# A one-core decoder layer: expert steps of the later blocks one weight load later, and a new order of work on every engine

**Profiler page.** How to read it: one execution, slowest core, us unless ns; L and a number is a source line. 1 busy time by engine, 2 the same in 40 slices (tenths; PEclk the granted TensorE clock), 3 DMA queues, 4 the chain that set the end, 5 groups by cost and what they waited for, 6 DMA issues and landing times. The chain is left out here.

```text
span 435.9 us, 7122 instructions
## 1 busy us (share of the span) xinstructions
PE 415.6 (95%) x2601; PEld 356.2 (82%) x2601; DVE 265.3 (61%) x660; ACT 243.1 (56%) x402; POOL 178.1 (41%) x161
## 2 busy tenths in 40 slices
PE   2989999899999999899999999999999999999996
PEld 1856578678788788788898898898898998989996
DVE  4868779978699977967766548332424432443324
ACT  3787984699468994779456345232334323333321
POOL 1222634154704624231921743443253346426353
PEclk9999999999999999999999999999999999999999
DMA  7705030102100220010110200010020012104102
GB/s 263 271 2 169 0 125 23 48 26 72 45 7 2 72 74 2 0 26 1 29 45 2 74 0 2 21 47 5 2 73 2 2 49 71 27 2 133 61 0 74
DMA packets 11666, 21.20 MB, mean 49 GB/s; under 512 B 1264, under 2 KB 6128, under 8 KB 11632
## 3 DMA queue, kind: packets, MB, share of 16 engines
q1 hardware_dynamic: 11344, 20.75, 14.6%
q10 hardware_dynamic: 288, 0.01, 0.0%
HBM read 18.65 MB, written 2.10 MB: 48 GB/s over the span
## 5 line engine op out<-in xcount | busy, mean ns | idle before, releaser
L1130 PE MATMUL bank<-x3t_parts,w_hi 128*128 128x512 f32 (+1 forms) x640 | 167.4, 351 | 0.0
L435 POOL TENSOR_TENSOR h_lo<-h_raw,h_hi 128x512 fp32r<-128x512 f32 x64 | 82.8, 1301 | 158.9 <-ACT h_hi L765 158.8
L1130 PEld LDWEIGHTS bank<-x3t_parts,w_hi 128*128 128x128 f32 x640 | 110.4, 189 | 15.3 <-issue 1.3
L1130 PE MATMUL bank<-x3t_parts,w_lo 128*128 128x512 f32 (+1 forms) x320 | 111.3, 348 | 0.0
L1800 DVE TENSOR_TENSOR h_raw<-bank,h_raw 128x512 f32<-128x512 f32 x64 | 44.0, 688 | 91.0 <-ACT h_raw L761 74.3
L761 ACT ACTIVATE h_raw<-bank 128x512 f32<-128x512 f32 x64 | 37.9, 598 | 80.6 <-PE bank L1130 80.5
L1130 PE MATMUL bank<-w_hi,h_hi 128*128 128x256 f32 x256 | 73.9, 289 | 1.4 <-POOL h_lo L435 1.0
L1130 PE MATMUL bank<-w_hi,h_lo 128*128 128x256 f32 x256 | 72.3, 282 | 0.0
L1130 PE MATMUL bank<-w_lo,h_hi 128*128 128x256 f32 x256 | 71.9, 281 | 0.0
L1811 DVE SCALAR_TENSOR_TENSOR x_all<-bank,combine,x_all 128x256 f32<-128x256 f32 x128 | 55.5, 478 | 22.7 <-PE bank L1130 22.4
L1130 PEld LDWEIGHTS bank<-x3t_parts,w_lo 128*128 128x128 f32 x320 | 60.6, 189 | 7.8
(11 more groups left out here) (145 smaller groups left out, 607.8 us busy)
## 6 DMA issues: line engine op xcount, KB each, us to landing
w_raw<-w_experts SPq DMA_DIRECT2D x14, 512.0 KB, 3.6
w_raw<-w_experts SPq DMA_DIRECT2D x14, 256.0 KB, 2.9
out<-x_all SPq DMA_DIRECT2D x8, 256.0 KB, 3.3
x_all<-x SPq DMA_DIRECT2D x1, 1792.0 KB, 11.3
ctx_in<-ctx_t SPq DMA_DIRECT2D x3, 512.0 KB, 5.0
h_raw<-ctx_t SPq DMA_DIRECT2D x2, 512.0 KB, 6.3
ctx_in<-ctx_t SPq DMA_DIRECT2D x3, 256.0 KB, 3.1
w_raw<-w_xy SPq DMA_DIRECT2D x2, 256.0 KB, 4.3
```

The source lines that it names most:

```text
L435: pool.tensor_tensor(hidden(h_lo, n, f), hidden(h_raw, n, f), hidden(h_hi, n, f).bitcast(F32), ALU.subtract).then_inc(hlo_done.sem, 1)
L1130: last = pe.matmul(dst, p(k), q(k), start=(n == 0), stop=(n == 3 * C - 1))
```

**Old kernel.**

| | before |
|---|---|
| median of 3 runs | 437.96 us (437.79 to 438.03) |
| the profiled execution | 437.69 us |
| its span in the profile | 435.9 us |
| TensorE matmul busy | 415.6 us (95%), 2601 matmuls |
| VectorE busy | 265.3 us (61%) |
| ScalarE busy | 243.1 us (56%) |
| GpSimd busy | 178.1 us (41%) |
| DMA moved | 21.20 MB |

**Computes.**

```python
x = x + attn(layernorm(x), W_xy, ig_w, ig_b, ag_w, ag_b, a_param, conv_w, conv_b, W_resid)
#   xr, y = split(x @ W_xy.T); xc = causal conv of 4 taps; gates = sigmoid(block-diagonal(xc))
#   h = scan of a*h + multiplier*xc*gate; out = (gelu(y) * h) @ W_resid.T
x = x + xattn(layernorm(x), ctx, wq, wk, wv, wo)
#   softmax(q k / 16) v over the 64 cached rows of ctx and the 64 new rows of the sequence
x = x + ffn(layernorm(x), Wg, Wu, Wd, Wr, temperature)
#   weights(x) by sigmoid(x @ Wr / T); out = sum over e of weights[e] * ((silu(x @ Wg[e]) * (x @ Wu[e])) @ Wd[e])
```

**Modification.** Five things change. The list of loads becomes 15 long instead of 14, and blocks 2 to 4 join one load later (the number of steps stays 40). The last step whose down product shares banks moves from 8 to 16. The transposed x3 of block 0 is split into hi and lo straight from the PSUM banks, by ScalarE and VectorE, where GpSimd did both halves from SBUF; the router of block 0 waits for that split. The second tile of x comes in on ScalarE's DMA queue. The call lists of all five engines are in a new order; the start of each and the middle of TensorE's list are shown.

```diff
+SPLIT_FROM_BANKS = 1
 LOADS = ((0, (0,)),
          (1, (0,)),
          (2, (0,)),
          (3, (0, 1)),
-         (4, (0, 1, 2)),
+         (4, (0, 1)),
          (5, (0, 1, 2)),
-         (6, (0, 1, 2, 3, 4)),
+         (6, (0, 1, 2)),
          (7, (0, 1, 2, 3, 4)),
          (0, (1, 2, 3, 4)),
          (1, (1, 2, 3, 4)),
          (2, (1, 2, 3, 4)),
          (3, (2, 3, 4)),
-         (4, (3, 4)),
-         (5, (3, 4)))
+         (4, (2, 3, 4)),
+         (5, (3, 4)),
+         (6, (3, 4)))
-    (2, (('v', 2),)), (5, (('v', 3),)), (7, (('v', 4),))
+    (3, (('v', 2),)), (7, (('v', 3),)), (10, (('v', 4),))
-    EARLY = 8
+    EARLY = 16
-        split3 = tally("x3_split", 2 * C)
+        split3 = tally("x3_split", [C if b < SPLIT_FROM_BANKS else 2 * C for b in range(NB)])
+        x3_hi = tally("x3_hi", C)
# SyncE
-            for t in range(TILES[0]):
-                sp_eng.dma_start(x_all[:, t, :], x_tiles[:, t, :]).then_inc(s_x0[t], 16)
+            sp_eng.dma_start(x_all[:, 0, :], x_tiles[:, 0, :]).then_inc(s_x0[0], 16)
# ScalarE
+            for t in range(1, TILES[0]):
+                act.dma_start(x_all[:, t, :], x_tiles[:, t, :]).then_inc(s_x0[t], 16)
             act.dma_start(vec[:], channel_vecs).then_inc(s_vec, 16)
             act.dma_start(temp[:], temperature.partition_broadcast(P)).then_inc(s_vec, 16)
+            def round_t3(b, c):
+                at = P * START[b]
+                act.wait_ge(t_done[2].sem, t_done[2].at(b, c + 1))
+                act.activation(x3t_hi[:, c, at:at + WIDTH[b]], pS[c][:, 0:WIDTH[b]], ACT.Copy).then_inc(x3_hi.sem, 1)
+            round_w_xy(0)
+            for c in range(2):
+                take_t1(0, c)
             softplus_exp()
-            for c in range(2):
-                round_w_xy(c)
-            for c in range(2):
-                take_t1(0, c)
+            round_w_xy(1)
# TensorE
                 pe.wait_ge(t_taken[2].sem, t_taken[2].at(b, C))
+                if b < SPLIT_FROM_BANKS:
+                    pe.wait_ge(split3.sem, split3.all(b))
...
-            attend(3)
-            for c in range(2):
-                half_of_gate_up(8, c)
-            for c in range(2):
-                y(4, c)
-            half_of_gate_up(9, 0)
             t3(3)
-            half_of_gate_up(9, 1)
-            resid(4, 0)
+            for c in range(2):
+                half_of_gate_up(11, c)
             router(3)
-            down(8)
+            half_of_gate_up(12, 0)
             logits_transpose(3)
...
-            for c in range(2):
-                half_of_gate_up(14, c)
+            half_of_gate_up(15, 0)
+            down(14)
+            half_of_gate_up(15, 1)
             t3(4)
-            down(13)
+            half_of_gate_up(16, 0)
             router(4)
+            down(15)
+            half_of_gate_up(16, 1)
             logits_transpose(4)
# VectorE
+            def rest_of_t3(b, c):
+                cols = slice(P * START[b], P * START[b] + WIDTH[b])
+
+                dve.wait_ge(x3_hi.sem, x3_hi.at(b, c + 1))
+                dve.wait_ge(t_taken[2].sem, t_taken[2].at(b, c + 1))
+                dve.tensor_tensor(x3t_lo[:, c, cols], pS[c][:, 0:WIDTH[b]], x3t_hi[:, c, cols].bitcast(F32), ALU.subtract)\
+                    .then_inc(split3.sem, 1)
-            softplus_argument()
             ln_statistics(0, 0)
             normalize(0, 0)
+            rest_of_w_xy(0)
+            for c in range(2):
+                rest_of_t1(0, c)
+            softplus_argument()
             decay_argument()
-            for c in range(2):
-                rest_of_t1(0, c)
-            for c in range(2):
-                rest_of_w_xy(c)
-            decay_series()
```

More of the change, by code:

```diff
@@ L490, in _ @@
             expert_lo(4, 2)
-            for c in range(2):
-                expert_lo(5, c)
-            for c in range(2):
-                input_gate(3, c)
+            inverse_deviation(1, 2)
+            input_gate(3, 0)
+            expert_lo(5, 0)
+            input_gate(3, 1)
+            expert_lo(5, 1)
+            inverse_deviation(0, 4)
+            expert_lo(5, 2)
+            for c in range(2):
+                rest_of_h(6, c)
+            expert_lo(6, 0)
+            rest_of_h(7, 0)
+            inverse_deviation(1, 3)
+            expert_lo(6, 1)
+            expert_lo(6, 2)
             inverse_deviation(2, 2)
@@ L555, in _ @@
             for c in range(2):
[L556 to L560, removed]
+                rest_of_h(24, c)
+            rest_of_h(25, 0)
             for c in range(2):
                 rest_of_h(26, c)
[L563 to L569, removed]
             expert_lo(10, 2)
@@ L572, in _ @@
                 expert_lo(11, c)
+            for c in range(2):
+                rest_of_h(27, c)
+            for c in range(2):
+                rest_of_h(28, c)
+            rest_of_h(29, 0)
+            rest_of_h(30, 0)
             expert_lo(11, 2)
+            rest_of_h(30, 1)
             for c in range(2):
-                rest_of_h(30, c)
+                expert_lo(12, c)
             for c in range(2):
                 rest_of_h(31, c)
+            expert_lo(12, 2)
             rest_of_h(32, 0)
@@ L581, in _ @@
             for c in range(2):
[L582 to L585, removed]
+                expert_lo(13, c)
+            rest_of_h(34, 0)
+            expert_lo(13, 2)
+            rest_of_h(34, 1)
             rest_of_h(35, 0)
@@ L791, in _ @@
                 tanh_of(0, c)
-            for c in range(2):
-                square(0, c)
+            square(0, 0)
             take_fold(0)
+            square(0, 1)
             for c in range(2):
@@ L834, in _ @@
             take_kctx(2, 1)
             for c in range(2):
+                take_kctx(3, c)
+            for c in range(2):
+                round_t3(0, c)
+            for c in range(2):
                 take_t3(0, c)
[L837 to L842, removed]
             for c in range(2):
                 take_kctx(4, c)
+            take_logits(0)
             gelu(1, 1)
+            route_tanh(0)
@@ L859, in _ @@
+            expert_hi(2, 1)
             silu(2, 0)
-            round_h(1, 0)
+            expert_hi(3, 0)
             for c in range(2):
-                sigmoid(2, 0, c)
-            take_knew(1, 0)
+                take_knew(1, c)
+            take_xr(2, 0)
             round_h(2, 0)
[L865 to L871, removed]
@@ L881, in _ @@
+            for c in range(2):
+                take_t3(1, c)
+            decay_of(2, 0)
+            take_logits(1)
+            route_tanh(1)
+            decay_of(2, 1)
             for c in range(2):
-                root(2, c)
+                tanh_of(2, c)
+            for c in range(2):
+                square(2, c)
+            route_exponentials(1)
             for c in range(2):
@@ L885, in _ @@
             for c in range(2):
-                gelu(2, c)
-            silu(3, 0)
+                root(2, c)
+            gelu(2, 0)
             for c in range(2):
[L889 to L892, removed]
+                silu(4, c)
+            gelu(2, 1)
+            silu(5, 0)
+            for c in range(2):
+                round_h(4, c)
+            round_h(5, 0)
             for c in range(2):
                 take_t1(3, c)
-            silu(4, 0)
-            route_tanh(1)
-            take_xr(3, 0)
+            expert_hi(4, 1)
+            expert_hi(5, 0)
+            for c in range(2):
+                take_xr(3, c)
             for c in range(2):
@@ L901, in _ @@
                 take_t2(2, c)
[L902 to L914, removed]
+            expert_hi(5, 1)
+            silu(6, 0)
             for c in range(2):
                 sigmoid(3, 0, c)
-            take_tp(2)
-            take_vnew(2, 1)
+            round_h(6, 0)
             for c in range(2):
@@ L924, in _ @@
                 tanh_of(3, c)
+            square(3, 0)
             for c in range(2):
-                square(3, c)
-            for c in range(2):
-                take_vctx(3, c)
+                take_knew(2, c)
+            silu(6, 1)
+            square(3, 1)
+            silu(7, 0)
+            round_h(6, 1)
             for c in range(2):
@@ L977, in _ @@
                 gelu(4, c)
+            exponentials(3)
+            take_vnew(3, 0)
+            for c in range(2):
+                silu(9, c)
+            take_tp(3)
+            take_vnew(3, 1)
+            round_h(9, 0)
+            silu(10, 0)
+            round_h(9, 1)
+            round_h(10, 0)
+            take_vctx(4, 0)
+            expert_hi(7, 0)
             for c in range(2):
                 take_t3(3, c)
-            round_h(8, 0)
-            for c in range(2):
-                silu(9, c)
@@ L1034, in _ @@
[L1034 to L1046 removed]
+                round_h(20, c)
+            silu(21, 0)
+            expert_hi(10, 0)
+            round_h(21, 0)
             for c in range(2):
@@ L1104, in _ @@
                 silu(36, c)
-            for c in range(2):
```

(184 more changed lines are left out.)

650 lines of the change are left out of this document (313 added, 337 removed).

**After the run.** The edit hardly moved the run time (+0.19%).

The changed kernel takes 438.56 us (median of 22 runs, 437.22 to 440.67) where the kernel before takes 437.90 us (22 runs, 437.63 to 438.11). The ratio is 1.0019, with a 95% interval of 1.001 to 1.0028. The loss is small, and the runs of the changed kernel spread over 3.4 us where those of before spread over 0.5 us. The profiled execution took 438.64 us and its span is 436.9 us, 1.0 us over the one of before.

What follows compares the result with a forecast made beforehand. The prediction took TensorE to bound the kernel, so only waits before its long matmul run and the drain behind it could change. Its sum was 438.0 - 1.3 - 1.5 = 435.2 us, stated as 435.1 us, range 431.0 to 439.0 us.

Steps and rivals of the forecast that it cites:

- an earlier start: At the kernel's start: statistics first and half the weights split put the first large product 1.3 us earlier.
- fewer waits in the middle: At 80 to 120 and 160 to 200 us: more independent work returns a third of 4.6 us TensorE waits, 1.5 us.
- the one way to a slower kernel that it named: Bank hand-over at step 16: up to 1.0 us open on eight steps, 4 us more, about 440.5 us; slower 0.27.
- TensorE bounds the kernel: From 272.12 to 427.73 us TensorE runs 972 matmuls back to back, 0.16 us each; the change removes none.
- the chain behind it passes it on: Behind the first large product: block 0's recurrent chain passes on the 1.3 us gained at the start.
- The 15th load adds work only where there is room: The extra load adds work on ScalarE, GpSimd and the DMA queue only, which have room; no time was charged.

**Why the prediction was wrong.**

The forecast was 435.1 us (its own sum gives 435.2 us), a gain of 2.8 us from an earlier start (1.3 us) and from fewer waits in the middle (1.5 us); the time rose by 0.66 us (438.56 us against 437.90 us). That this lies inside the stated range of 431.0 to 439.0 us is no credit to the working: both terms of the sum failed, and the one way to a slower kernel that it named was not the one that came.

**The main cause.** The new order of the lists gives back, around block 2, all that the new start wins. With the second tile of x on its old queue and everything else changed, the kernel took 437.97 us, level with the kernel before, although by 40 us TensorE had lost 1.3 us less than before; from 40 us to the end it lost 10.3 us instead of 8.7 us, 1.6 us more. (Lost time is what the gaps between matmul starts exceed the usual gap of their kind by.) The waits of TensorE between 98 and 128 us went from 1.1 us to 4.4 us. The longest, 1.9 us, was for the residual add of block 2, which VectorE reached only after a normalization of block 3. That normalization took 3.27 us and not the 1.38 us of most others like it: two of its four operations ran beside subtractions of GpSimd and took 1.36 us each, where 0.41 us is the time without. With that one call moved earlier besides, where it took 1.96 us, the wait was 0.8 us and the time 437.01 us: 0.96 us for the move alone. The other 0.6 us of the 1.6 us were not taken apart by a run; waits of 1.2, 0.8, 0.7 and 0.6 us are left there. And even with both faults undone the kernel stands 1.9 us over the forecast: the 1.5 us of the middle never came.

**The second cause** is what carries the result from level to slower. With the second tile of x on ScalarE's queue the large load of x landed at 17.6 to 18.7 us in the five traces of such kernels, and at 16.4 to 16.6 us in the three with the tile on SyncE's queue. Putting the tile back brought the median from 438.56 us to 437.97 us and eleven of twelve runs from a spread of 3.4 us to 0.6 us (the twelfth took 439.71 us). That the tile's queue makes the landing later and, together with the new lists, the runs uneven is shown by that run. With the old lists it does not: with the new start alone on the kernel before, the tile on ScalarE's queue too, x landed at 18.5 us and eleven runs lay within 0.9 us.

How the queue does it is not shown. That it goes by way of the temperature's 4-byte packets, which start later behind the tile, is read from the packet counts only (63 packets on SyncE's queue between 4.5 and 6.0 us, 237 before) and was not tried by moving the temperature's load. And the landing has a rival as the cause of the spread: the time at which TensorE's clock rises from the 1.2 to the 2.4 GHz level. It was at 11.0 to 12.5 us in three of the five traces with the tile on ScalarE's queue and at 16.2 and 16.9 us in the two others; with the tile on SyncE's queue it was at 13.9 to 15.8 us. Eleven products at the lower level cost 2.3 us, about as much as the two groups lie apart into which the runs of two such kernels fell. Traces of one kernel in both groups would decide it, and there are none. The Trainium skill, page "DMA: Bandwidth & Descriptors", section "Issuing engines are not separate DMA queues", says that starting transfers on several engines "will only save the time on the sequencer it takes to initiate the DMA". The traces agree: the issue of the weights moved from 1.72 us to 1.26 us, and the landing of the large load moved the wrong way. The same page, section "Queues, rings and completion order", says that each DMA engine takes turns between queues by packet, which would let a queue of tiny packets hold up one of large ones; what that page calls a packet is a group of descriptors, though, and no run here isolates it.

Point by point:

- *TensorE bounds the kernel, and the last 156 us keep their length.* Right: 972 matmuls in 155.71 us, against 155.61 us.
- *The start gives 1.3 us, because the chain behind it passes it on.* The mechanism at the start was right and even larger, 1.67 us at the first large product. The step "the recurrent chain passes that on" failed: it treats the landing of the load of x for block 1 as fixed, which came 1.9 us later in the trace. Put alone on the old kernel the start gave 0.6 us (437.36 us against 437.97 us).
- *A third of the 4.6 us of waits at 80 to 120 and 160 to 200 us comes back, 1.5 us.* This is the step that failed. Those two windows gave 0.7 us. But the idle time was summed over the windows where there was some and not over those where there was none to lose: 120 to 160 us went from 0.03 us of idle TensorE to 1.92 us. More independent work for blocks 0 and 1 was supposed to fill the gaps; the new list uses it up to 100 us, where the kernel is 3.0 us ahead, and leaves the residual product and transposes of blocks 2 and 3 back to back, and twice a router and the transpose of its logits (1.8 us of waits for the logits in all).
- *The 15th load adds work only where there is room.* No wait of TensorE in the trace is for an expert load or its split; it was not run alone. Nor was the split of block 0's transposed x3 straight from the banks; TensorE waits 0.4 us for it once.
- *The strongest way to a slower kernel is the later hand-over of banks, up to 1 us on each of eight steps.* Wrong, as far as it was tried: with the hand-over at step 11 instead of 16, five of the eight steps taken back, the kernel took 438.76 us, the same within the noise, and lost 10.4 us behind 40 us as against 10.3 us. The 2.9 us at the end of the trace, from which the price was worked out, are no idle time of TensorE even there: it runs the down product of the step before in them, and its waits in the last 9 us are too short to be listed.

**What to carry to other kernels.**

When an order of fixed lists is refitted, compare it stretch by stretch, including the stretches where the busiest engine was full, and look for dependent pairs that have become neighbours: one call of VectorE in the wrong place cost 0.96 us here, more than the new start alone brought (0.6 us). Look also at what the other engines do beside such a call: the same VectorE operation took 0.41 us alone and 1.36 us beside a GpSimd subtraction. A gain at the start is only worth what the transfers behind it allow: check when the next large load lands, also when the transfer that was moved is small and on another queue. And when the runs of a kernel start to spread, look first at what its first 20 us wait for, and at the spacing of equal matmuls there, which tells the level of TensorE's clock where the page's clock row does not.

**What the runs showed that I had not expected.**

- What TensorE loses by 40 us reached the end of the changed kernel one for one: 12.0, 13.6 and 14.4 us by 40 us, and 10.3 or 10.4 us behind it in each. Moves of the start were not absorbed by any slack later on.
- A transfer of 128 KB on a second queue, issued at 0.80 us, went with a landing of the 1792 KB load on the first queue that was 1.0 to 2.3 us later, over eight traces, and with the new lists, though not with the old ones (0.9 us), the spread of the whole kernel went from about 0.6 us to 3.4 us.
- With one swap on VectorE the runs fell into two groups 2 us apart (437.0 to 437.3 us and 438.9 to 440.1 us). The granted clock may be what divides them: the seven runs of this case whose mean clock was 0.996 all took 439.15 us or more, and three of them are in this slower group. But the other slower runs show 0.998 or 0.999, as some fast ones do, and that mean leaves out the time before the clock's record begins, 11 to 17 us in the traces. The one profiled run is of the faster group.
- The page's clock row reads as full speed from the first slice on in all the traces, while equal matmuls start 0.43 us apart before the clock's record begins, as late as 16.9 us, and 0.22 us apart behind it.
- A switch of ScalarE's function table took 1.28 us and the next instruction started right behind it (load at 115.03 us, silu at 116.33 us). The Trainium skill, page "ScalarE: Activation LUTs", section "What ACT_TABLE_LOAD costs", gives about 1283 ns for the load, and the trace agrees; it adds a drain of about 1380 ns per switch, which this trace does not show.
